# Local attention: weighted values of the last block ahead of the value products of this one

**Profile.** The page is one execution under the profiler, slowest core; times in us unless marked ns, Lnnn a source line. Parts: engine busy times, 40 slices in busy tenths (PEclk is TensorE's granted clock), DMA queues, the critical chain, the costliest instruction groups (busy, mean ns, idle before and its releaser), DMA issues.

```text
span 3503.2 us, 57274 instructions
## 1 busy us (share of the span) xinstructions
PE 3046.4 (87%) x19008; PEld 1922.9 (55%) x19136; DVE 2048.8 (58%) x3792; ACT 2006.7 (57%) x4973; POOL 762.1 (22%) x652
## 2 busy tenths in 40 slices
PE   6788999888888899988888889998898888999888
PEld 4564555556555555555655555555565555555555
DVE  6565555556655555555665555555567555555555
ACT  5564555556556455555665545555566555555655
POOL 3221111223322111122342211112234221101322
PEclk9998999899889899988998999998899999999889
DMA  2000011000000011000000000100000001110000
GB/s 99 1 1 25 25 29 31 2 1 2 30 1 1 25 32 28 26 1 1 1 30 1 1 29 28 32 23 1 1 1 30 1 1 31 32 32 17 1 1 7
DMA packets 45861, 57.99 MB, mean 17 GB/s; under 512 B 13776, under 2 KB 34896, under 8 KB 45392
## 3 DMA queue, kind: packets, MB, share of 16 engines
q1 hardware_dynamic: 45648, 55.21, 5.2%
HBM read 53.09 MB, written 2.10 MB: 16 GB/s over the span
## 4 chain that ended last, share of the span: by engine, by line
PE 62%; DVE 14%; ACT 13%; issue 9%; POOL 1%; DVEq 0%; ACTq 0%; DMA 0%; SPq 0%
PE psum L546 12%; PE psum L501 5%; ACT psum L676 5%; PE psum L399 4%; PE psum L368 4%; PE psum L527 3%; PE psum L529 3%; PE psum L383 3%; PE psum L315 3%; PE psum L341 3%; PE psum L449 3%; PE psum L456 2%; PE psum L294 2%; PE psum L450 2%; PE psum L317 2%
## 5 line engine op out<-in xcount | busy, mean ns | idle before, releaser
L745 ACT ACTIVATE aprobs<-psum,acol 128x512 f32<-128x512 f32 (+3 forms) x768 | 442.7, 581 | 577.5 <-PE psum L532 385.4
L546 PE MATMUL psum<-aprobs,v 128*128 128x512 f32 (+3 forms) x1536 | 662.9, 513 | 41.7 <-ACT aprobs L745 41.3
L1008 DVE CUSTOM_DVE_ANT_0 junk<-psum,arow 128x128 f32<-128x128 f32 (+7 forms) x512 | 387.5, 758 | 461.2 <-PE psum L503 460.9
L244 POOL TENSOR_TENSOR rot<-rot,tsin 128x512 f32<-128x512 f32 x256 | 327.9, 1281 | 888.6 <-DVE tsin L869 888.6
L527 PE MATMUL psum<-aqq,akk 128*128 128x512 f32 (+3 forms) x768 | 482.4, 628 | 0.0
L272 POOL TENSOR_TENSOR aqm<-aqq,ones 64x512 fp32r<-64x512 f32 x128 | 162.3, 1268 | 1428.7 <-DVE aqq L981 1428.7
L676 ACT ACTIVATE psum<-psum,negm 128x128 f32<-128x128 f32 x1024 | 355.6, 361 | 99.5 <-DVE negm L880 99.2
L253 POOL TENSOR_TENSOR rot<-rot,rn 128x512 f32<-128x512 f32 x256 | 261.9, 1044 | 218.8 <-ACT rn L661 218.4
L546 PEld LDWEIGHTS psum<-aprobs,v 128*128 128x128 f32 x1536 | 241.9, 195 | 82.7 <-ACT aprobs L745 49.8
L501 PE MATMUL psum<-akk,aqq 128*128 128x512 f32 (+3 forms) x768 | 250.3, 382 | 41.4 <-DVE mz L1008 32.7
L399 PE MATMUL psum<-pt,vw 64*128 64x128 f32 x2048 | 262.9, 279 | 11.7 <-issue 11.7
(11 more groups left out here) (119 smaller groups left out, 5994.4 us busy)
## 6 DMA issues: line engine op xcount, KB each, us to landing
arow<-a_rows SPq DMA_DIRECT2D x64, 512.0 KB, 4.3
awq<-a_proj SPq DMA_DIRECT2D x64, 64.5 KB, 1.9
xn<-xt SPq DMA_DIRECT2D x5, 512.0 KB, 3.3
tab<-tables SPq DMA_DIRECT2D x2, 1024.0 KB, 8.3
awv<-a_val SPq DMA_DIRECT2D x32, 64.0 KB, 1.9
abv<-a_bv SPq DMA_DIRECT2D x32, 64.0 KB, 3.4
awo<-a_out SPq DMA_DIRECT2D x32, 64.0 KB, 1.8
out<-x SPq DMA_DIRECT2D x4, 512.0 KB, 4.1
```

The costliest lines, as they stand in the source:

```text
L244: nc.gpsimd.tensor_tensor(r, r, tsin[:, i, :], ALU.add).then_inc((addq_done, addk_done)[i], 1)
L546: mm(psum[:, 6 + b, q0 - b * HALF:HALF], v[j][:, kb, :], aprobs[:, c % 3, 0:qn], start=(kb == 0), stop=end, skip_group_check=True).then_in ...
L745: fn(aprobs[:, c % 3, 0:qn], psum[:, 4 + c % 2, 0:qn], ACT.Exp, bias=acol[:, j, kb:kb + 1], scale=D ** -0.5).then_inc(ap_done, 1)
L1008: nc.vector.tensor_tensor_reduce(junk[:, n % 2, 0:kn], psum[:, bank:bank + 2, :].rearrange("p a c -> p (a c)")[:, 0:kn] if n >= 4 else psu ...
```

**Old kernel.**

- time, median of 3 runs: 3508.96 us (3505.41 to 3509.1)
- time of the profiled execution: 3505.04 us
- its span: 3503.2 us
- PE busy: 3046.4 us (87%)
- DVE busy: 2048.8 us (58%)
- ACT busy: 2006.7 us (57%)
- POOL busy: 762.1 us (22%)
- chain that ended last: PE 62%, DVE 14%, ACT 13%, issue 9%

**Reference program.**

```python
def local_attention(q, k, v):          # 8 heads, windows of 64 tokens
    bq = q.reshape(b, h, w, WINDOW, d) * QK_SCALE
    bk, bv = (look_around(bk), look_around(bv))     # a window and the one before it
    sim = jnp.einsum('bhwid,bhwjd->bhwij', bq, bk)
    sim = jnp.where(mask, -jnp.finfo(sim.dtype).max, sim)
    attn = jax.nn.softmax(sim, axis=-1)
    out = jnp.einsum('bhwij,bhwjd->bhwid', attn, bv)

def _layer(x, ...):
    ...                                 # shift, q, k, v, l2norm, rotary
    o = local_attention(q, k, v)
    x = x + o @ wo
    ...                                 # layer norm, gated MLP
x = x + 0.5 * _L0_ffn_ref(_layernorm(x), ...)
x = x + _L0_attn_ref(_layernorm(x), ...)
x = x + 0.5 * _L0_ffn_ref(_layernorm(x), ...)
```

**Patch.** In each step TensorE's instructions of `weighted(c - 1)` stand ahead of those of `values(c)`, where they stood behind them. Nothing else is different: the other engines' programs are the same.

```diff
                         turned_probs(c - 1)
                     if c < NB:
                         scores(c)
-                        values(c)
                     if c:
                         weighted(c - 1)
+                    if c < NB:
+                        values(c)
                     if c + 1 < NB:
                         turned(c + 1)
                     if c + 3 < NB:
```

**Forecast.** The prediction took TensorE (busy 8.40 of a block's 8.45 us) and the chain from scores to turned probabilities as both full; 112 blocks x 1.0 us added 112 us to 3509 us, giving 3621 us, range 3588 to 3645 us.

**Outcome.** Slower: a run takes 4.6% more time than it did.

The changed kernel takes 3669.26 us (median, 3665.82 to 3670.33) against 3507.26 us of the kernel before, here over four runs of each: ratio 1.046, 95% interval 1.0442 to 1.0478, so 162 us slower. The forecast was 3621 us with 3588 to 3645 us as the range; the direction holds, the time lies 24 us above the range.

What follows compares the result with a forecast made beforehand.

Steps and rivals of the forecast that it cites:

- The delay of a step: In a local attention block, value products ending 1.9 us later keep ScalarE's second copy back, and what follows, by 1.0 us.
- The slack: Before ScalarE's second copy: products ending some 1.9 us later, near 80.5 us, delay the copies' end by only 1.0 us.
- The chain: Within a block: second half's exponentials, probabilities, key copy and turns follow the late copies by 1.0 us, less about 0.1.
- The second path: On TensorE, turns of queries and keys lose cover because they reuse the banks being copied; no time of its own.
- 112 steps of 1.0 us: Seven of 9 steps in each of 16 layers hold both pieces of work and lose 1.0 us each: 112 us.
- the last step at unchanged speed: At a layer's end: the last step with both pieces counted as another 1.0 us shift, with no term for the clock.
- The strongest way to the other side: ScalarE's idle time, 8.45 less 6.95 us a block, absorbs the delay; time stays 3509 us; chance of no change 0.03.

**Why the prediction was right in direction and too low in time.**

**Main cause.** Putting the weighted values (some 1.95 us) ahead of the value products makes the products end later than ScalarE wants to copy them. ScalarE runs its program in order, and the copies stand between the two halves of the exponentials, so the second half is late, and with it the probabilities, the key copy, the turns (transposes on TensorE) of the probabilities and the next scores. Each of steps 1 to 6 of a layer went from 8.43 to 9.39 us, 93 us over 16 layers. Step 7, the last with value products, has the same delay of 0.95 us, 15 us in all: from its maxima to the end of the layer it is 11.76 us where the clock stays full, against 10.81 us before. And TensorE's clock now falls ahead of the last weighted values in every layer, to a granted 0.51 over the last 9 us of the first, where before it fell behind them in 15 of 16 layers: 243.1 us in the 16 ends against 16 x 11.76 = 188.2 us at full clock, 55 us. Together 163 us; 162 us were measured.

**The delay of a step: right.** The prediction said that the products, 1.9 us later, would keep ScalarE's second copy back by 1.0 us. In the kernel before they had ended about 1 us ahead of it (at 78.55 us, with the second copy from about 80.21 - 0.61 = 79.60 us), and a step became 0.96 us longer. The slack is real: with half of the weighted values ahead of the products, 1.0 us of work, a step takes 8.48 to 8.55 us and the kernel 3523 us. The chain is real as well: with ScalarE's copies moved behind all exponentials in step 7 alone, the end of a layer fell to 9.94 us and the kernel from 3669 to 3564 us, though TensorE kept the new order (55 us of that are the clock's loss, which went too). The Trainium skill, "PSUM — Partial Sum Buffer", section "Engine vs sequencer instructions", calls ScalarE's queue strictly first in, first out; the trace agrees, with 0.64 us of idle time ahead of the copies in each of 112 steps while the second half's scores had long been ready.

**The second path: there, its size open.** The prediction said that the turns of queries and keys lose TensorE's cover, since they write the PSUM banks that are being copied, and gave this no time of its own. With the copies moved behind the exponentials in steps 1 to 7, steps 5 and 6 fell to 8.40 us, but steps 1 to 4, which have the query and key products behind the turns, only to 9.16 us. In those steps both paths lie close together: in the changed kernel TensorE idles 0.41 us for the key copy after all its other work, so the exponentials' path is the longer one. What the second path would cost alone was not measured, since that edit makes the copies later too.

**112 steps of 1.0 us: right.** Seven steps in each of 16 layers were to lose 1.0 us each. The measured 93 us in steps 1 to 6 and 15 us in step 7 are 108 us, against 112 us.

**The step that failed: the last step at unchanged speed.** The prediction read the granted clock of 1.00 in a full block and counted step 7 as one more shift of 1.0 us, with the durations at the end of a layer as they were. It so put a term of 55 us at nothing. Ahead of the last turns of the probabilities TensorE has nothing to do but wait for the second half's probabilities; that wait was 1.48 us and became 2.38 us. In the first layer of the kernel before, the turns and weighted values behind it ran at 1.00 and took 5.21 us to the addition of the result, and the clock fell 1.2 us later, where it did not touch them; after, they ran at 0.51 and took 8.88 us. What the prediction kept at unchanged speed thus stood just ahead of a fall of the clock that the rows of a full block do not show. Eight 128x128 matmuls of the identity put into that wait kept 1.00 up to the addition in all 16 layers and brought the kernel to 3616 us: 53 us less, and close to the 3621 us of the forecast, which had no such term.

**A first explanation that fell.** That step 7's longer wait alone drops the clock is not so. With the new order in steps 1 to 6 alone, and so the old wait of 1.49 us, the ends of layers took 12.2 to 12.4 us, 1.5 us more than before, with a granted clock of 0.75 in the last 6.8 us (3621 us in all). With the new order in step 7 alone, 6 of 16 ends kept the full clock and ten did not (3542 us). So both the longer steps ahead and the longer wait bear on it; how much each does, and why ends of one and the same kernel differ, stays open.

The Trainium skill, "TensorE: Matmul & The Clock Gate", section "What's actually happening", says that the array's clock has two states and is set by how busy the engine has been recently. The runs here agree: the same matmuls behind the same late probabilities ran at 0.5 with the wait empty and at 1.00 with it filled.

**The strongest way to the other side** was that ScalarE's idle time of 1.5 us in a block absorbs the delay. It did not: that time lies elsewhere in the step, ahead of the turned probabilities and the first maxima, and the new wait of 0.64 us came on top.

**What to carry to other kernels.**

When two pieces of one engine's work trade places, ask for each result when its reader comes to it: what is moved ahead of a result costs little up to the slack between its end and that reader (here 0.05 to 0.12 us a step for 1.0 us of work), and in full beyond it (0.96 us for 1.95 us). On an engine that runs in order, what waits behind such a reader is late as well, even where it needs nothing of it; moving that independent work ahead of the reader in one step of each layer won back 105 us here, the clock's 55 us among them. Then look at where the delay leaves TensorE idle, and where the granted clock falls already: if the fall moves ahead of the last work of a stretch, the loss, 3.4 us a layer here, can be larger than the delay that moved it, 0.95 us.

**What the runs showed of the hardware that was not expected.**

- In the changed kernel the clock fell behind a wait of 2.38 us, at or close to the turns that ended it (they took 1.02 instead of 0.66 us in the first layer), and ahead of the weighted values in all 16 layers. In the kernel before, with a wait of 1.48 us at the same place, it held through the addition in 15 of 16 layers and fell 0.6 to 2.1 us behind it.
- The longer wait alone did not settle it: with the new order in step 7 alone, a wait of 2.37 us and steps of 8.43 us ahead of it, the clock fell ahead of the addition in ten layers and held in six.
- The fall depends on more than the last gap: with the same last gap of 1.49 us and steps of 9.39 instead of 8.43 us ahead of it, the clock fell for part of the stretch in every layer.
- Once in the changed kernel it fell within the steps (one step of 10.84 us instead of 9.39 us), and the end of that layer was the shortest of the 16, 13.28 us.
